# A graph layer on one core: the first pair's rows gathered from x and projected edge by edge

**Profile.** How to read it: one execution, slowest core, us unless ns; L and a number is a source line. 1 busy time by engine, 2 the same in 40 slices (tenths; PEclk the granted TensorE clock), 3 DMA queues, 4 the chain that set the end, 5 groups by cost and what they waited for, 6 DMA issues and landing times.

```text
span 1041.0 us, 36853 instructions
## 1 busy us (share of the span) xinstructions
PE 888.3 (85%) x10504; PEld 585.8 (56%) x10504; DVE 768.9 (74%) x2273; ACT 430.6 (41%) x1288; POOL 775.1 (74%) x826
## 2 busy tenths in 40 slices
PE   6889888888888888888888888888888888888887
PEld 5566655555555555555555555555555555555554
DVE  5768777777777777777777777777777777777776
ACT  4434444434343434343434343434343434343433
POOL 7777777777777777777777777777777777777773
PEclk8999999999999999999999999999999999999999
DMA  9444444444444444444444444444444444444442
GB/s 278 128 117 97 117 102 113 101 113 100 115 101 115 100 113 101 115 98 109 105 110 105 110 105 109 104 110 103 113 102 112 101 114 102 114 101 112 102 112 53
DMA packets 126264, 115.33 MB, mean 111 GB/s; under 512 B 59874, under 2 KB 103852, under 8 KB 126220
## 3 DMA queue, kind: packets, MB, share of 16 engines
q0 software_dynamic: 38688, 66.08, 26.3%
q1 hardware_dynamic: 61356, 34.95, 13.2%
q10 hardware_dynamic: 26208, 14.16, 4.6%
HBM read 108.18 MB, written 6.92 MB: 111 GB/s over the span
## 4 chain that ended last, share of the span: by engine, by line
POOL 37%; issue 35%; DMA 13%; DVE 6%; PE 3%; DVEq 2%; ACT 1%; POOLq 1%; ACTq 1%; SPq 0%
POOL arena L535 36%; DMA arena<-h_table,index 11%; DVE arena L889 4%; PE bank L1184 1%; DVE arena L880 1%; DMA index<-src_dram 1%; PE bank L1225 1%; DMA xa_t<-xa_dram 1%; POOL acc_k L522 1%; PE bank L1158 1%; DVEq L345 1%; POOLq L531 0%; ACT newton L678 0%; DVEq L364 0%; DVE newton L973 0%
## 5 line engine op out<-in xcount | busy, mean ns | idle before, releaser
L535 POOL DMA_INDIRECT arena<-h_table,index x806 | 762.4, 946 | 250.2 <-issue 223.4
L1184 PE MATMUL bank<-arena,selector 128*32 128x192 f32 (+2 forms) x6448 | 371.8, 331 | 131.9 <-DVE arena L889 131.9
L1184 PEld LDWEIGHTS bank<-arena,selector 128*32 128x32 f32 x6448 | 221.7, 109 | 218.1 <-DVE arena L889 181.4
L889 DVE TENSOR_TENSOR arena<-bank,arena 128x288 f32<-128x288 f32 x806 | 331.6, 447 | 0.0
L880 DVE TENSOR_TENSOR arena<-bank,arena 128x256 f32<-128x256 f32 x461 | 179.5, 389 | 204.9 <-DMA arena<-h_table,index 183.1
L1158 PE MATMUL bank<-weights,hidden 64*128 64x224 f32 x1614 | 217.4, 380 | 0.3 <-issue 0.3
L1158 PEld LDWEIGHTS bank<-weights,hidden 64*128 64x128 f32 x1614 | 136.9, 187 | 108.1 <-issue 70.0
L917 DVE TENSOR_TENSOR selector<-arena,bank 128x1024 f32<-128x1024 f32 x116 | 126.0, 1086 | 15.9 <-issue 4.9
L1142 PE MATMUL bank<-edges,weights 128*128 128x512 f32 x232 | 120.8, 603 | 2.3 <-DMA edges<-edges_dram 2.3
L587 ACT ACTIVATE hidden<-bank 128x512 f32<-128x512 f32 x116 | 63.0, 544 | 136.2 <-PE bank L1142 74.2
L636 ACT ACTIVATE acc_t<-acc_k 128x512 f32 (+1 forms) x57 | 36.0, 631 | 174.7 <-DVE acc_c L938 161.6
(11 more groups left out here) (107 smaller groups left out, 504.7 us busy)
## 6 DMA issues: line engine op xcount, KB each, us to landing
edges<-edges_dram SPq DMA_DIRECT2D x59, 256.0 KB
arena<-h_table,index POOLq DMA_INDIRECT x806
edges<-edges_dram SPq DMA_DIRECT2D x59, 192.0 KB
rows_in<-rows_dram ACTq DMA_DIRECT2D x57, 80.5 KB
out_dram<-normed ACTq DMA_DIRECT2D x57, 80.0 KB
xa_t<-xa_dram ACTq DMA_DIRECT2D x57, 64.0 KB
index<-src_dram SPq DMA_DIRECT2D x171, 2.0 KB
h_table<-arena SPq DMA_DIRECT2D x6, 320.0 KB, 3.3
```

What stands on the lines that cost most here:

```text
L535: pool.indirect_dma_start(out=gathered[:, j, :], out_offset=None, in_=table, in_offset=bass.IndirectOffsetOnAxis(ap=index[g // 2][:, col:c ...
L889: last = nc.vector.tensor_tensor(bass.AP(arena, products_at + (2 * g + k) * PROD, [[ARENA, P], [KIND_STEP, 3], [V_CH, 3], [1, V_CH]]), kin ...
L1184: last = nc.tensor.matmul(sums_ps[ab][c * WINDOW:(c + 1) * WINDOW, to:to + count * length], selector[:, j * P + c * WINDOW:j * P + (c + 1) ...
```

**Old kernel.**

- time, median of 3 runs: 1045.19 us (1043.43 to 1047.64)
- the profiled execution: time, span: 1042.95 us, 1041.0 us
- TensorE matmul busy: 888.3 us (85%)
- VectorE busy: 768.9 us (74%)
- GpSimd busy: 775.1 us (74%)
- ScalarE busy: 430.6 us (41%)
- DMA, mean over the span: 111 GB/s
- granted TensorE clock: 0.992 of full speed

**Reference program.**

```python
def _forward(node_features, node_attr, edge_attr, edge_scalars, lin1_ws, lin1_wv, fc_w1, fc_w2, ...):
    s = node_features[:, :64]
    v = node_features[:, 64:].reshape(n, 32, 3)
    h_s = s @ lin1_ws * a * _inv(64)                                   # 3125 nodes, projected
    h_v = jnp.einsum('nci,cd->ndi', v, lin1_wv) * a[:, :, None] * _inv(32)
    w = silu(edge_scalars @ fc_w1 * _inv(64)) @ fc_w2 * _inv(64)       # 103125 edges x 224
    w1, w2, w3, w4, w5 = jnp.split(w, [64, 128, 160, 192], axis=-1)
    es, ev = h_s[edge_src], h_v[edge_src]                              # gather by source node
    m_s1 = w1 * es * e0
    m_s2 = w4 * jnp.einsum('eci,ei->ec', ev, e1) * _inv(3)
    m_v1 = (w2 * es)[:, :, None] * e1[:, None, :]
    m_v2 = w3[:, :, None] * ev * e0[:, :, None]
    m_v3 = w5[:, :, None] * jnp.cross(ev, e1[:, None, :]) * _inv(2)
    agg = segment_sum(the messages, edge_dst) * 0.25                   # edges are sorted by edge_dst
    # agg @ lin2, plus the self connection of node_features, silu and sigmoid gates
# output: layernorm(x + _forward(x, ...)), 3125 x 160, float32
```

**Modification.** For the first pair alone, GpSimd gathers rows of x with the node attribute (161 floats) into a new buffer `raw`, without waiting for the table. In four rounds (4, 4, 4 and 2 tiles) TensorE transposes these rows (`turn_raw`), ScalarE copies the transposes out of PSUM (`copy_raw`), TensorE multiplies them with the first projection's weights, packed for this order of columns (`multiply_raw`), and ScalarE scales the result by the node attribute and writes it back into `raw` (`finish_raw`). VectorE's products of the first pair read `raw`; those of later pairs read `gathered` as before. GpSimd's memset of `acc_k` goes: ScalarE clears half of it and both parts of `acc_c`, VectorE the other half. ScalarE also takes over the zeroing of the PSUM sums from VectorE. The first index load is issued near the start, the others stay behind the weight scalings. SyncE loads the second pair's indices as soon as the first pair's gathers have landed.

```diff
+    RAW_SPLIT = [*range(0, SLOTS, BATCH), SLOTS]
+    def raw_banks(i):
+        return banks[2 + 2 * (i % 2):4 + 2 * (i % 2)]
+    def raw_result(i, k):
+        one, two = raw_banks(i)
+        return two[:, P + k * FEAT:P + (k + 1) * FEAT] if k < 2 else one[:, (k - 2) * FEAT:(k - 1) * FEAT]
...
             load_weights(0)
             for k in range(BATCHES):
                 load_x(k)
+            load_weights(1)
...
-            load_weights(1)
+            load_weights(2)
             load_edges(0, 0)
             sp.dma_start(dst_tiles[:, :], dst_tiles_d).then_inc(s_dstt, 16)
             load_edges(1, 0)
-            sp.wait_ge(s_zeroed, 3)
+            sp.wait_ge(s_zeroed, 5)
             sp.dma_start(xb, xb_d).then_inc(s_xb, 16)
-            load_weights(2)
+            load_weights(3)
...
+                to_next_pass(False)
+                sp.reg_mov(index_reg, pair_reg)
+                following = pair_of(sp, index_reg)
                 to_next_pass(False)
                 after = pair_of(sp, pair_reg)
+                for q in range(len(INDEX_COLS)):
+                    for j in range(*INDEX_COLS[q]):
+                        sp.wait_ge(s_gather[j], 16)
+                    load_index(q, following)
                 for half in range(len(HALVES)):
-                    edges_of_next(1, half, after)
-                load_next(1, False)
+                    edges_of_next(1, half, following)
+                sp.wait_ge(s_attr_ps, 2)
+                sp.dma_start(attr[:, :], attr_d[:, bass.ds(following * PAIR_ATTR, PAIR_ATTR)]).then_inc(s_attr, 16)
+                for half in range(len(HALVES)):
+                    edges_of_next(2, half, after)
...
-            pool.memset(acc_k[:, :], 0.0).then_inc(s_zeroed, 1)
-            def gather_pair(it, final):
+            for g in range(NG):
+                if g % 2 == 0:
+                    pool.wait_ge(s_index[g // 2], 16)
+                for j in slots_of(g, False):
+                    col = j - INDEX_COLS[g // 2][0]
+                    pool.indirect_dma_start(
+                        out=raw[:, j, :], out_offset=None, in_=rows_d,
+                        in_offset=bass.IndirectOffsetOnAxis(ap=index[g // 2][:, col:col + 1], axis=0))\
+                        .then_inc(s_gather[j], 16)
+            def gather_pair(it, final, second=False):
                 for g, (ab, ts) in enumerate(GROUPS):
                     if g % 2 == 0:
                         pool.wait_ge(s_index[g // 2], it * 16 + 16)
-                    pool.wait_ge(s_prod, it * NG + (g + 1))
+                    if not second:
+                        pool.wait_ge(s_prod, it * NG + (g + 1))
                     pool.sem_inc(s_slot, 1)
                     for j in slots_of(g, final):
...
                             .then_inc(s_gather[j], 16)
             with pool.register("pool_iteration") as reg:
-                pool.reg_mov(reg, 1)
-                gather_pair(0, False)
+                pool.reg_mov(reg, 2)
+                gather_pair(1, False, True)
                 pool.wait_ge(s_ctl, 1)
-                with pool.Fori(1, iterations(pool)):
+                with pool.Fori(2, iterations(pool)):
                     gather_pair(counted(pool, reg), False)
                     pool.reg_add(reg, reg, 1)
                 gather_pair(counted(pool, reg), True)
...
+            def load_first_index(q):
+                a, b = INDEX_COLS[q]
+                act.dma_start(index[q][:, :], src_d[0:1, :, a:b].rearrange("a p n -> (a p) n")).then_inc(s_index[q], 16)
             for k, (a, b) in enumerate(zip(X4_SPLIT, X4_SPLIT[1:])):
                 act.dma_start(x4[:, a * P:b * P], x4_d[:, a * P:b * P]).then_inc(s_x4[k], 16)
                 if k == 0:
+                    load_first_index(0)
                     act.dma_start(node_attr[:, :], node_d).then_inc(s_nodes, 16)
             def scale(rows, col, n, by):
...
             scale((0, S_CH), C_PA, P, 1 / math.sqrt(S_CH)).then_inc(s_lin1, 1)
             scale((S_CH, P), C_PA, P, 1 / math.sqrt(V_CH)).then_inc(s_lin1, 1)
             scale((0, P), C_PB, P, 1 / math.sqrt(V_CH)).then_inc(s_lin1, 1)
-            for q, (a, b) in enumerate(INDEX_COLS):
-                act.dma_start(index[q][:, :], src_d[0:1, :, a:b].rearrange("a p n -> (a p) n")).then_inc(s_index[q], 16)
+            for q in range(1, len(INDEX_COLS)):
+                load_first_index(q)
             act.dma_start(attr[:, :], attr_d[:, 0:PAIR_ATTR]).then_inc(s_attr, 16)
             act.wait_ge(s_ones, 1)
             zeros = ones[:, :].rearrange("p (i c) -> p i c", i=1).to_broadcast([P, node_tiles, P])
-            for c in range(2):
+            sets = [acc[:, c * NN:(c + 1) * NN] for acc, cs in ((acc_k, (2, 3)), (acc_c, (0, 1))) for c in cs]
+            for c in range(4):
                 if c == 1:
                     act.wait_ge(s_x[BATCHES - 2], 16)
                     act.dma_start(dst_units[:, :], dst_units_d).then_inc(s_dstu, 16)
-                nc.scalar.activation(acc_c[:, c * NN:(c + 1) * NN].rearrange("p (i c) -> p i c", c=P), zeros, ACT.Copy,
+                    act.wait_ge(s_weights[1], 16)
+                    scale((0, S_CH), C_R1, FEAT, 1 / math.sqrt(S_CH)).then_inc(s_lin1, 1)
+                    scale((S_CH, P), C_R1, FEAT, 1 / math.sqrt(V_CH)).then_inc(s_lin1, 1)
+                    scale((0, P), C_R2, BATCH * R2_COLS, 1 / math.sqrt(V_CH)).then_inc(s_lin1, 1)
+                nc.scalar.activation(sets[c].rearrange("p (i c) -> p i c", c=P), zeros, ACT.Copy,
                                      scale=0.0).then_inc(s_zeroed, 1)
             def silu(k, half, first):
...
                 nc.scalar.activation(attr_ps[half], attr[:, a:a + attr_ps[half].shape[1]], ACT.Copy)\
                   .then_inc(s_attr_ps, 1)
+            def copy_raw(i):
+                act.wait_ge(s_raw_turned, i + 1)
+                n = RAW_SPLIT[i + 1] - RAW_SPLIT[i]
+                one, two = raw_banks(i)
+                to = raw_t[i % 2]
+                nc.scalar.activation(to[:, 0:n * P], one[:, 0:n * P], ACT.Copy).then_inc(s_raw_copied, 1)
+                nc.scalar.activation(to[0:n * V_CH, BATCH * P:], two[0:n * V_CH, 0:P], ACT.Copy).then_inc(s_raw_copied, 1)
+            def finish_raw(i):
+                act.wait_ge(s_raw_mm, i + 1)
+                for k, j in enumerate(range(*RAW_SPLIT[i:i + 2])):
+                    nc.scalar.activation(raw[:, j, 0:FEAT], raw_result(i, k), ACT.Copy, scale=raw[:, j, FEAT:FEAT + 1])\
+                      .then_inc(s_raw, 1)
+            copy_raw(0)
             act.wait_ge(s_const, 1)
             act.wait_ge(s_spans, 1)
             eye = ident[0:n_units, 0:n_units]
             nc.scalar.activation(diag[:, 0:n_units], eye, ACT.Copy, scale=lo[0:n_units, 0:1])
             nc.scalar.activation(diag[:, n_units:], eye, ACT.Copy, scale=passes[0:n_units, 0:1]).then_inc(s_diag, 1)
-            act.wait_ge(s_h_sb, 2 * BATCHES)
-            for half in (0, 1):
-                lay_attributes(0, half)
+            finish_raw(0)
+            lay_attributes(0, 0)
+            copy_raw(1)
+            finish_raw(1)
             silu(0, 0, True)
+            copy_raw(2)
             silu(0, 1, True)
-            act.wait_ge(s_weights[2], 16)
+            finish_raw(2)
+            copy_raw(3)
+            finish_raw(3)
+            act.wait_ge(s_raw, SLOTS)
+            lay_attributes(0, 1)
+            act.wait_ge(s_sums_zero, 1)
+            for u in (0, 1):
+                nc.scalar.activation(sums_ps[u][:, 0:SUMS], ones[:, 0:1].to_broadcast([P, SUMS]), ACT.Copy, scale=0.0)\
+                  .then_inc(s_copied[u], 1)
+            act.wait_ge(s_weights[3], 16)
...
+            nc.vector.memset(acc_k[:, 0:2 * NN], 0.0).then_inc(s_zeroed, 1)
...
-            nc.vector.memset(sums_ps[0][:, 0:SUMS], 0.0).then_inc(s_sums_zero, 1)
-            nc.vector.memset(sums_ps[1][:, 0:SUMS], 0.0).then_inc(s_sums_zero, 1)
...
+                    if first:
+                        dve.wait_ge(s_raw, j0 + k + 1)
+                    else:
+                        dve.wait_ge(s_gather[j0 + k], it * 16 + 16)
                 wv = w[:, 0:n * W_COLS].rearrange("p (t c) -> p t c", t=n)
-                es = gathered[:, j0:j0 + n, 0:S_CH].rearrange("p t (a c) -> p t a c", a=1)\
+                of = raw if first else gathered
...
+            dve.wait_ge(s_table, BATCHES * 16)
...
+            def turn_raw(i):
+                one, two = raw_banks(i)
+                if i >= 2:
+                    pe.wait_ge(s_raw, RAW_SPLIT[i - 1])
+                for k, j in enumerate(range(*RAW_SPLIT[i:i + 2])):
+                    pe.wait_ge(s_gather[j], 16)
+                    nc.tensor.transpose(one[:, k * P:(k + 1) * P], raw[:, j, 0:P], ident[:, :])
+                for k, j in enumerate(range(*RAW_SPLIT[i:i + 2])):
+                    last = nc.tensor.matmul(two[k * V_CH:(k + 1) * V_CH, 0:P], raw[:, j, P:FEAT], ident[:, :],
```

(85 more changed lines are left out.)

**After the run.** Run time went up by 1.8%.

The changed kernel takes 1064.8 us (median of 4 runs, 1061.67 to 1065.52) against 1045.78 us for the kernel before: a ratio of 1.0177, 95% interval 1.0148 to 1.0207. It is slower; whether by more or by less than 2% the interval leaves open. Its profiled execution took 1061.67 us with a span of 1059.8 us, 18.7 us more than the profiled execution before; the other three runs took 2.7 to 3.9 us more than that, and no trace shows where. The median is outside the predicted range by 0.8 us, on the side that was forecast.

What follows compares the result with a forecast made beforehand. GpSimd's train of 806 gathers was taken to bound the kernel. +15 us for TensorE's late loop entry, -1.5 for a warmer clock and -3 for slack gave about +10 us: 1055 us predicted, range 1041 to 1064.

Steps and rivals of the forecast that it cites:

- the predicted range: Whole kernel: a time of 1041 to 1064 us around the predicted 1055 us.
- the side that was forecast: Whole kernel: slower, chance 0.72, against same 0.13 and faster 0.15.
- GpSimd's train sets the time: GpSimd's 806 gathers, one every 1.25 us from 18.07 us, plus a tail of about 15 us, make the time.
- The early gathers win nothing, since pair 2's gathers wait for pair 1's products: 14 early gathers could gain up to 14 us, but wait at pair 2 for pair 1's products and index reload.
- TensorE enters its loop 13 to 18 us late, taken as 15: TensorE's loop behind the four rounds: entry at 40 to 45 us instead of 26.7, +15 us in the sum.
- the 23 us estimated: ScalarE ahead of the rounds: four clears of 2.88 us finished at about 13.5 + 1.2 + 8.6 = 23 us.
- about 2.4 us for its products: TensorE's products in one round of four tiles: about 2.4 us, within 4 to 5.5 us for the round.
- A warmer clock gives 1.5 us back: A warmer clock makes up part of the late entry: -1.5 us in the sum.
- 3 us of slack at pair 2: Between VectorE's second group at 48.9 us and gather 28 at 53.1: slack 4 us less the index load, -3.

**Why the prediction had the direction right and the size too small.**

The main cause of the slowdown is that four rounds of transposing, copying, multiplying and scaling for the first pair stand ahead of TensorE's loop. With the rounds alone left out the changed kernel took 1.0030 times the time before (1.0020 to 1.0039) instead of 1.0177 times. With them TensorE entered its loop 18.7 us late, the gathers of pair 2 waited for that loop's first products, and they went out 16.7 us late. The numbers below come from one profiled execution each of six kernels: the two of the change and four variants, which load pair 1's indices early, leave out the rounds, move three clears to GpSimd, or hold back the loop of the kernel before by products of ones.

- **GpSimd's train sets the time** was right. One gather goes out every 1.25 us, and the end came 989.1 to 989.6 us after the first gather of pair 2 in five of six kernels, whose start moved by up to 16 us. A delay at pair 2 was made up in none of them. The changed kernel's own profile needed 991.3 us. Its gathers show a median of 949 ns against 946, about 2 us over its 778 gathers from pair 2 on; why stays open, and the kernel with early indices, otherwise the same, did not show it.
- **The early gathers win nothing, since pair 2's gathers wait for pair 1's products**, was right. Loading pair 1's indices early moved its gathers 8.7 us ahead and left the ratio at 1.0184. Even with the rounds left out, GpSimd waited 9.21 us ahead of pair 1 and 7.69 us ahead of pair 2.
- **TensorE enters its loop 13 to 18 us late, taken as 15**: this term was too small; it was 18.7 us (45.35 against 26.7), outside its own bounds. The clears were not the reason that it was too small, as they ended 2 us earlier than the 23 us estimated. The first round was priced at the full clock, about 2.4 us for its products. TensorE had been without work for 6 us by then, the granted clock of that stretch was 0.58, and from copy to scaling it took 5.6 us; in the next two rounds, and in the first round with three clears moved to GpSimd, 3.1 us. The last copy of the edge attributes into PSUM, which TensorE's loop waits for, also stands behind the last scaling.
- **A warmer clock gives 1.5 us back** came out in size, by luck: the loop's first pass, from entry to VectorE's second group of pair 1, took 20.9 us instead of 22.3, but its clock was the lower of the two. The granted clock over that pass stands ahead of the last two numbers of each row, for the kernel before, the changed kernel, and the kernel before held back by products of ones (ahead of it stand the stretch, its length, and the busy time of TensorE, its weight loads, VectorE, ScalarE and GpSimd):

```profile
26.66:48.94 22.28, 19.63 (x218) 13.10 (x217) 16.90 (x49) 10.81 (x33) 16.80 (x19) 0.90 0.48 127
...
45.35:66.25 20.90, 20.33 (x216) 13.48 (x217) 12.89 (x39) 11.29 (x35) 4.99 (x6) 0.84 0.22 56
...
44.80:62.62 17.82, 17.25 (x217) 11.96 (x217) 12.80 (x39) 6.29 (x20) 7.44 (x8) 1.00 0.28 69
```

What came back was a wait. In the kernel before TensorE stood still in that pass until VectorE had its first products; in the changed kernel they were done at 45.04 us, ahead of the entry, and no wait of that kind was over 0.3 us:

```profile
31.07 1.67 PE L1184 MATMUL bank<-arena,selector 128*32 128x160 f32 x16 [2.08 <-DVE arena L889]
```

The clock took part of it back: the changed kernel entered its loop at the lower level, 1.2 GHz, and took 1.86 us for eight products that took 1.03 us at 1.00. An estimate from the rows: a mean of 0.84 over 20.9 us is 6.7 us at the lower level, which costs 3.3 us; against the 17.8 us at 1.00, where the wait is gone too, it was 3.1 us.

- **3 us of slack at pair 2** was the step that failed outright. In two of the traces (early indices, loop held back) the index load is what released pair 2's first gather. The 4 us between VectorE's second group and the gather were there, but they are what an index reload takes: from the end of that group to the gather 4.1 to 4.75 us in all six kernels. In the trace before, the gather waited 0.69 us instead of the usual 0.30. The slack was zero, and the prediction had left about 1 us for a load that the same trace shows taking longer, by the issue at 49.11 us and the gather at 53.69.

That index load and the gather behind it, in SyncE's and GpSimd's timelines of the kernel before:

```profile
49.11 0.34 SPq L407 DMA_DIRECT2D index<-src_dram  x1
...
53.69 0.94 POOL L535 DMA_INDIRECT arena<-h_table,index  x1 [0.69 <-issue]
```

In the changed kernel the same load was issued at 66.42 us and its gather started at 70.39, so 2 KB took 4.0 to 4.6 us from issue to use. The Trainium skill, "DMA: Bandwidth & Descriptors", section "Anatomy of one DMA — SWDGE (gpsimd) path", gives DMAs that GpSimd issues a fixed cost of about 2 us that doesn't shrink with their size, most of it in the confirmation that the data has landed. The traces agree that a tiny load isn't cheap, but for these loads, issued by SyncE, the time to the gather is about twice that, and here the measurement decides.

Put together with measured terms: +18.7 for the late entry, -1.4 for the shorter first pass, -0.6 for the reload and the wait ahead of the gather, is +16.7 us at pair 2's first gather (70.39 against 53.69). The prediction's +15, -1.5 and -3 made about +10. So the sum was short by 3.7 us at the entry and by 2.4 us at the slack; the other 2 us of the 18.7 us between the profiled executions (1061.67 against 1042.95) are the train's.

**What to carry to other kernels.**

A head start for the engine that sets the pace is worth only what the next dependence behind it leaves: find the first later item that waits for another engine (here pair 2's gathers), and read its slack as that time less the whole reload between them, from issue to use. Work moved into a prologue is paid for the most part if the steady loop starts behind it (here 16.7 us of an 18.7 us late entry, and 13.6 of 18.1 where nothing but filling products held the loop back), and a chain that hops between two engines costs its waits as well as its work. Price TensorE's part of such a chain at the clock that its own waits leave it.

**What was not expected of the hardware.**

Two late entries of TensorE into its loop, at nearly the same time, did not cost the same: with products of ones ahead of it (entry at 44.80 us) pair 2's gather was delayed by 13.6 us, with the rounds ahead of it (entry at 45.35 us) by 16.7 us. The rows differ in the clock: 1.00 from 40 to 60 us in the first case, 0.77 and then 0.89 in the second, after waits. In neither first pass did TensorE wait more than 0.4 us at a time, so the 3.1 us between the passes (17.8 and 20.9 us) are the clock's. The Trainium skill, "TensorE: Matmul & The Clock Gate", section "What's actually happening", lists 1.2 GHz as the default for an idle array; the traces agree, with 0.50 granted from 22 to 28 us in the changed kernel, behind 6 us without a product.
